# First attention of a two-layer block: one list of 16 steps, the mask on VectorE, the scaling of probabilities on ScalarE, and halves of heads exchanged by transfers

**Profile.** How to read it: one execution, slowest core, us unless ns; L and a number is a source line. 1 busy time by engine, 2 the same in 40 slices (tenths; PEclk the granted TensorE clock), 3 DMA queues, 4 the chain that set the end, 5 groups by cost and what they waited for, 6 DMA issues and landing times. The chain is left out here.

```text
span 1908.2 us, 25777 instructions
## 1 busy us (share of the span) xinstructions
PE 1639.1 (86%) x8600; PEld 1241.2 (65%) x8600; DVE 1232.5 (65%) x2288; ACT 774.2 (41%) x1684; POOL 498.2 (26%) x405
## 2 busy tenths in 40 slices
PE   6799998999889997999649999999497787788958
PEld 1577786777677786777446888876376444544647
DVE  5488876788588876888564455454725665766444
ACT  2354544454344543445222222221324654655241
POOL 0553423343153423332112222220450000000250
PEclk9899999999989999999858999999799998999879
DMA  5210101000010101000102222120200000000011
GB/s 193 61 45 12 50 1 37 25 29 23 3 50 12 45 7 34 18 1 1 46 5 74 88 60 88 49 66 1 57 10 1 1 1 1 1 1 1 23 61 45
DMA packets 34714, 63.28 MB, mean 33 GB/s; under 512 B 4621, under 2 KB 4621, under 8 KB 34595
## 3 DMA queue, kind: packets, MB, share of 16 engines
q1 hardware_dynamic: 33875, 61.70, 10.4%
q10 hardware_dynamic: 720, 0.06, 0.0%
HBM read 59.64 MB, written 2.11 MB: 32 GB/s over the span
## 5 line engine op out<-in xcount | busy, mean ns | idle before, releaser
L766 ACT ACTIVATE a_probs<-banks,a_negmax 128x128 f32<-128x128 f32 (+3 forms) x256 | 134.9, 528 | 229.0 <-DVE a_negmax L811 228.8
L607 POOL TENSOR_TENSOR a_turned<-a_by_cos,a_by_sin 128x512 f32<-128x512 f32 x80 | 104.0, 1300 | 377.4 <-DVE a_by_sin L798 377.2
L1517 ACT ACTIVATE a_stack_probs<-banks,a_negmax 128x128 f32<-128x128 f32 (+3 forms) x256 | 120.8, 524 | 114.1 <-DVE a_negmax L1569 113.0
L821 DVE TENSOR_SCALAR a_probs<-a_probs,a_rsum 128x128 f32<-128x128 f32 (+3 forms) x256 | 156.3, 611 | 9.0
L811 DVE TENSOR_REDUCE a_negmax<-banks 128x1 f32<-128x128 f32 (+3 forms) x256 | 122.0, 481 | 62.0 <-PE banks L698 59.4
L1436 PE MATMUL banks<-ident,a_stack_probs 128*128 128x128 f32 x640 | 104.4, 290 | 49.8 <-ACT a_stack_probs L1517 24.3
L1569 DVE TENSOR_REDUCE a_negmax<-banks 128x2 f32<-128x256 f32 (+3 forms) x128 | 105.0, 820 | 59.7 <-PE banks L1425 58.5
L826 DVE TENSOR_TENSOR a_pt_lo<-banks,a_pt_hi 128x512 fp32r<-128x512 f32 x160 | 109.4, 686 | 45.0 <-ACT a_pt_hi L776 43.5
L1025 POOL TENSOR_TENSOR e_w_lo<-e_raw,e_w_hi 128x512 fp32r<-128x512 f32 x54 | 72.2, 1358 | 251.8 <-ACT e_w_hi L1019 251.7
L798 DVE TENSOR_TENSOR a_by_sin<-a_plain,a_table 64x512 f32<-64x512 f32 x160 | 125.8, 786 | 2.2
L94 PE MATMUL banks<-a_wo_hi,a_o_hi 128*128 128x512 f32 x256 | 106.6, 416 | 23.8 <-issue 11.9
(11 more groups left out here) (263 smaller groups left out, 4381.5 us busy)
## 6 DMA issues: line engine op xcount, KB each, us to landing
a_raw<-in_chunks SPq DMA_DIRECT2D x72, 256.0 KB, 2.6
e_raw<-in_expert_chunks SPq DMA_DIRECT2D x54, 256.0 KB, 2.8
m_wmod<-in_wmod SPq DMA_DIRECT2D x6, 1024.0 KB, 12.5
m_wmod<-in_wmod SPq DMA_DIRECT2D x24, 256.0 KB, 3.6
p_raw<-in_l_chunks SPq DMA_DIRECT2D x12, 256.0 KB, 3.0
x_first<-in_x SPq DMA_DIRECT2D x8, 256.0 KB, 7.0
a_raw<-in_wv_chunks SPq DMA_DIRECT2D x8, 256.0 KB, 2.5
x<-in_x SPq DMA_DIRECT2D x8, 256.0 KB, 4.0
```

Source lines behind the costliest of these rows:

```text
L766: eng.activation(probs[:, unit % 2, h, 0:w], score_banks[n % 3][:, 0:w], ACT.Exp, bias=negmax[:, n % ring:n % ring + 1], accum_out=rowsum[ ...
L821: eng.tensor_scalar(p_, p_, rsum[:, n % ring:n % ring + 1], None, ALU.mult)\
L1517: act.activation(probs[:, s % 2 * 2 + i, row[u]:row[u] + (u + 1) * P], score_banks[:, n % 2 * 2 + i, 0:(u + 1) * P], ACT.Exp, bias=negmax[ ...
```

**Starting point.**

| what | value |
|---|---|
| time, median of 3 runs | 1908.33 us |
| the profiled execution, its own time | 1909.98 us |
| its span in the profile | 1908.2 us |
| share of the span that PE, DVE, ACT, POOL are busy | 86%, 65%, 41%, 26% |
| first attention, start of line 698's matmuls, first and last | 83.1 and 918.2 us |
| busy from 83 to 925 us: PE | 192.73 + 194.28 + 192.84 + 194.53 = 774.4 us of 842 |
| busy there: DVE | 162.73 + 164.07 + 161.14 + 162.62 = 650.6 us |
| busy there: ACT | 100.37 + 101.18 + 98.67 + 99.77 = 400.0 us |
| row maximum, line 811, DVE | 122.0 us in 256, mean 481 ns |
| exponential, line 766, ACT | 134.9 us in 256, mean 528 ns |
| cosine product, line 796, DVE | 62.0 us in 80, mean 776 ns |
| sine products, line 798, DVE | 125.8 us in 160, mean 786 ns |
| weight transfers of 256 KB in the first attention, issue to landing | 2.6 us |

**Task.**

```python
def _rotate_half(x):
    x1, x2 = jnp.split(x, 2, axis=-1)
    return jnp.concatenate([-x2, x1], axis=-1)
B, T, _ = x.shape
q = (x @ wq).reshape(B, T, H, HD).transpose(0, 2, 1, 3)
k = (x @ wk).reshape(B, T, KV, HD).transpose(0, 2, 1, 3)
v = (x @ wv).reshape(B, T, KV, HD).transpose(0, 2, 1, 3)
cos, sin = _rope_cos_sin(T)
q = q * cos + _rotate_half(q) * sin
k = k * cos + _rotate_half(k) * sin
...
scores = jnp.einsum('bhtd,bhsd->bhts', q, k) * (1.0 / np.sqrt(HD))
mask = jnp.tril(jnp.ones((T, T), dtype=bool))
scores = jnp.where(mask, scores, -jnp.inf)
att = jax.nn.softmax(scores, axis=-1)
out = jnp.einsum('bhts,bhsd->bhtd', att, v)
out = out.transpose(0, 2, 1, 3).reshape(B, T, H * HD)
return out @ wo
```

**Modification.** The four turns and their loop become one list of 16 steps, written out in full on every engine, with the same order inside a step. The mask matmul goes; VectorE adds a bf16 tile `shade` to the scores, and in the same instruction writes the negated sum to `probs` in SBUF and its row minimum to `negmax`. The exponential reads and writes `probs`, and a score bank is free once the maximum is taken. The multiplication by the inverse row sum goes from VectorE to ScalarE. The two half products with sines become one of 128 partitions, on a copy of the projected head whose halves two transfers have exchanged in SBUF; it comes 4 places late, not 3. The scores of the first row block are 128 columns wide, not 256, in both attentions. The result tile is no longer zeroed first; the first head of each batch is copied into it.

```diff
-    sin = np.concatenate([sin[:HD0 // 2], -sin[HD0 // 2:]], axis=0)
+    sin = np.concatenate([-sin[HD0 // 2:], sin[:HD0 // 2]], axis=0)
...
-STEPS = 2 * B
...
+STEPS = KV0 * B
+K_HEAD = REP
...
-        by_cos = sb("by_cos", [P, T])
-        by_sin = sb("by_sin", [P, T])
+        swapped = sb("swapped", [P, 2, T])
...
-                    eng.wait_ge(s_["exped"], tr.before("S") + max(n - 2, 0))
...
-                    width = max(2 * P, (u + 1) * P)
-                    q = [t[:, s % 2, h, u * P:(u + 1) * P] for t in qk]
-                    kk = [t[:, s % 2, REP, 0:width] for t in qk]
-                    bank = score_banks[n % 3]
-                    three_passes(eng, bank[:, 0:width], q, kk, 0, True, False)
-                    eng.matmul(bank[:, u * P:(u + 1) * P], g.eye16[:, :], g.mask[:, :], start=False, stop=True)\
-                       .then_inc(s_["scores"], 1)
...
-                    eng.activation(probs[:, unit % 2, h, 0:w], score_banks[n % 3][:, 0:w], ACT.Exp,
-                                   bias=negmax[:, n % ring:n % ring + 1],
-                                   accum_out=rowsum[:, n % ring:n % ring + 1]).then_inc(s_["exped"], 1)
...
-        def dve_turn(eng, tr):
-            lags = {"S": [("max", 1), ("norm", 3)], "T": [("lo", 1)], "PV": [("lo", 3)],
-                    "PROJ": [("rotate", 3)],
-                    "V": [("lo", 3)], "OUT": [("add", 4)]}
...
-                    half = HD0 // 2
-                    eng.tensor_tensor(by_cos[:, :], plain[:, slot, :], table[:, 0, :], ALU.mult)
-                    for a, z in ((0, half), (half, 0)):
-                        last = eng.tensor_tensor(by_sin[z:z + half, :], plain[a:a + half, slot, :],
-                                                 table[a:a + half, 1, :], ALU.mult)
-                    last.then_inc(s_["rotated"], 1)
...
-                    eng.tensor_reduce(negmax[:, n % ring:n % ring + 1], score_banks[n % 3][:, 0:(u + 1) * P],
-                                      AX_X, ALU.max, negate=True).then_inc(s_["maxed"], 1)
...
-                    eng.reciprocal(rsum[:, n % ring:n % ring + 1], rowsum[:, n % ring:n % ring + 1])\
-                       .then_inc(s_["rsummed"], 1)
-                    eng.wait_ge(s_["rsummed"], tr.done(*op))
-                    p_ = probs[:, unit % 2, h, 0:(u + 1) * P]
-                    eng.tensor_scalar(p_, p_, rsum[:, n % ring:n % ring + 1], None, ALU.mult)\
-                       .then_inc(s_["normed"], 1)
...
-            body(eng, Turn(-1, ahead=True))
-            body(eng, Turn(0))
-            with eng.Fori(1, PAIRS - 1) as it:
-                body(eng, Turn(it))
-            body(eng, Turn(PAIRS - 1, more=False))
...
+            def swap(op):
+                n, half = number(op), HD0 // 2
+                sync.wait_ge(*evacuated(op))
+                if n >= 2:
+                    sync.wait_ge(s_["roped"], n - 1)
+                for a, z in ((0, half), (half, 0)):
+                    sync.dma_start(swapped[z:z + half, n % 2, :], plain[a:a + half, n % 2, :])\
+                        .then_inc(swapped_in[n % 2], 16)
...
+            work = [(weights[c - RAW][0] + 1 if c >= RAW else 0, load, c) for c in range(len(weights))]
+            work += [(at + 1, swap, op) for at, op in enumerate(ops) if op[0] == "PROJ"]
+            for _, what, which in sorted(work, key=lambda x: x[0]):
+                what(which)
...
+            def rotate(op):
+                n = number(op)
+                pool.wait_ge(s_["rotated"], n + 1)
+                if n >= 2:
+                    pool.wait_ge(s_["qk_done"], n - 1)
+                pool.tensor_tensor(turned[:, n % 2, :], plain[:, n % 2, :], swapped[:, n % 2, :], ALU.add)\
+                    .then_inc(s_["roped"], 1)
...
+            def score(op):
+                _, s, u, h = op
+                n = number(op)
+                if n >= 3:
+                    pe.wait_ge(s_["maxed"], n - 2)
+                if u == 0:
+                    if h == 0:
+                        pe.wait_ge(s_["qk_done"], done("PROJ", s, K_HEAD))
+                    pe.wait_ge(s_["qk_done"], done("PROJ", s, h))
+                three_passes(pe, score_banks[n % 3][:, 0:(u + 1) * P], [t[:, s % 2, h, u * P:(u + 1) * P] for t in qk],
+                             [t[:, s % 2, K_HEAD, 0:(u + 1) * P] for t in qk], 0, True, True)\
+                    .then_inc(s_["scores"], 1)
...
+            def plain_copy(op):
+                n = number(op)
+                act.wait_ge(s_["proj_mm"], n + 1)
+                if n >= 2:
+                    act.wait_ge(s_["roped"], n - 1)
+                act.activation(plain[:, n % 2, :], mm_banks[bank_of(op)][:, :], ACT.Copy,
+                               scale=float(HD0) ** -0.5 if op[2] < REP else 1.0).then_inc(freed[bank_of(op)], 1)
...
+            def exponential(op):
+                _, s, u, h = op
+                n = number(op)
+                p_ = probs[:, unit_of(s, u) % 2, h, 0:(u + 1) * P]
+                act.wait_ge(s_["maxed"], n + 1)
+                act.activation(p_, p_, ACT.Exp, scale=-1.0, bias=negmax[:, n % ring:n % ring + 1],
+                               accum_out=rowsum[:, n % ring:n % ring + 1]).then_inc(s_["exped"], 1)
+
+            def normalise(op):
+                _, s, u, h = op
+                n = number(op)
+                p_ = probs[:, unit_of(s, u) % 2, h, 0:(u + 1) * P]
+                act.wait_ge(s_["rsummed"], n + 1)
+                act.activation(p_, p_, ACT.Copy, scale=rsum[:, n % ring:n % ring + 1]).then_inc(s_["normed"], 1)
...
+            lags = {"S": [("exp", 0), ("norm", 3)], "T": [("turned", 0)], "PV": [("out", 0)],
+                    "PROJ": [("copy", 0), ("high", 6)], "V": [("value", 0)]}
...
+            def rotate(op):
+                n = number(op)
+                dve.wait_ge(swapped_in[n % 2], (n // 2 + 1) * 32)
+                dve.tensor_tensor(swapped[:, n % 2, :], swapped[:, n % 2, :], table[:, 1, :], ALU.mult)
+                dve.tensor_tensor(plain[:, n % 2, :], plain[:, n % 2, :], table[:, 0, :], ALU.mult)\
+                   .then_inc(s_["rotated"], 1)
...
+            def mask_and_max(op):
+                _, s, u, h = op
+                n, w, unit = number(op), (u + 1) * P, unit_of(s, u)
+                dve.wait_ge(s_["scores"], n + 1)
+                if h == 0 and unit >= 2:
+                    s2, u2 = divmod(unit - 2, TT)
+                    dve.wait_ge(s_["turned_mm"], done("T", s2, u2, u2))
+                dve.tensor_tensor_reduce(out=probs[:, unit % 2, h, 0:w], in0=score_banks[n % 3][:, 0:w],
+                                         in1=g.shade[:, TT * P - w:], scale=-1.0, scalar=-NEG, op0=ALU.add,
+                                         op1=ALU.min, accum_out=negmax[:, n % ring:n % ring + 1])\
+                   .then_inc(s_["maxed"], 1)
+
+            def inverse(op):
+                n = number(op)
+                dve.wait_ge(s_["exped"], n + 1)
+                if n >= ring:
+                    dve.wait_ge(s_["normed"], n - ring + 1)
...
+                if s < B:
+                    dve.tensor_copy(y, bank[:, :]).then_inc(freed[bank_of(op)], 1)
...
+            lags = {"S": [("max", 1), ("inverse", 2)], "T": [("turned", 1)], "PV": [("out", 3)],
+                    "PROJ": [("rotate", 4)], "V": [("value", 3)], "OUT": [("add", 4)]}
...
-                w = max(2, u + 1) * P
+                w = (u + 1) * P
...
+        g.shade = sb("shade", [P, TT * P], BF16)
...
+                pool.affine_select(out=g.shade[:, (TT - 1) * P:], in_=g.shade[:, (TT - 1) * P:],
+                                   compare_op=ALU.is_ge, fill=NEG, base=0, pattern=[[-1, P]],
+                                   channel_multiplier=1).then_inc(g.ready, 1)
```

More of the change, by code:

```diff
@@ L356, with attention_order @@
 V_AT = ((1, 0), (1, 4), (2, 4), (3, 2))
-STEPS = 2 * B
-KINDS = ("S", "T", "PV", "O", "OUT", "PROJ", "V")
-def attention_order(more):
+STEPS = KV0 * B
+K_HEAD = REP
+def attention_order():
+    first = [("PROJ", 0, K_HEAD), ("PROJ", 0, 0), ("V", 0, 0, 0), ("PROJ", 0, 1), ("V", 0, 0, 1), ("PROJ", 0, 2),
+             ("V", 0, 0, 2), ("PROJ", 0, 3), ("V", 0, 0, 3)]
     ops = []
@@ L381, in attention_order @@
         extra = {}
-        if s + 1 < STEPS or more:
-            for x, at in zip((4, 0, 1, 2, 3), PROJ_AT):
+        if s + 1 < STEPS:
+            for x, at in zip((K_HEAD, 0, 1, 2, 3), PROJ_AT):
                 extra.setdefault(at, []).append(("PROJ", s + 1, x))
-        if s == 0 or (s == STEPS - 1 and more):
+        if s % 4 == 0:
             for t, at in enumerate(V_AT):
-                extra.setdefault(at, []).append(("V", 1 if s == 0 else 0, t))
+                extra.setdefault(at, []).append(("V", s // 4, 1, t))
+        if s % 4 == 3 and s + 1 < STEPS:
+            for t, at in enumerate(V_AT):
+                extra.setdefault(at, []).append(("V", s // 4 + 1, 0, t))
         for u in range(TT):
@@ L404, in attention_order, with weight_order @@
```

(118 more changed lines are left out.)

309 lines of the change are left out of this document (101 added, 208 removed).

**After the run.** New time over old: 1.0345, so slower.

The changed kernel takes 1975.16 us, the median of 4 runs (1969.44 to 1977.56), beside 1908.38 us before (1907.9 to 1909.39): 3.45% slower, ratio 1.0345, interval 1.0321 to 1.0368. That is 66.8 us more, and 59 us above the upper end of the predicted range. The profiled execution's span is 1974.6 us.

A forecast was written before the change was run, and what follows sets the result against it. TensorE was taken to bound the first attention; 33 (mask) + 12 (less waiting on VectorE) + 3 (joints, zeroing) - 12 (exchange of halves) = 36 us gained, to 1872 us, between 1835 and 1916 us.

The forecast's parts named there:

- What bounds the kernel: First attention: TensorE bounds, busy 194.28 of 210 us at clock 0.98; about 68 of 842 us idle.
- I count 12 us lost on TensorE: Rotary products waiting for a copy and two transfers hold up the probabilities behind them on VectorE: 12 us lost.
- The strongest way to the other side: Transfers queued behind weights, scaling delaying transposes, slower narrow score matmuls: about 50 us lost, near 1922 us; slower 0.20.
- one more place of lag, about 1.1 us: Rotary product one place later, about 1.1 us, set against an estimated 2.5 us for copy and two transfers.
- Dropping the loop's joints and the zeroing gives about 3 us.: Joints between the loop's turns and zeroing of the result tile: dropping them gains about 3 us.
- Mask 33 us: Mask matmuls in the first attention: each costs TensorE about 0.13 us, so dropping 256 gains 33 us.
- relief 12 us: TensorE's 35.7 us of waiting for the low part of the probabilities shrinks as VectorE loses work: 12 us back.
- The 128-column scores, counted as 0: Narrower first blocks halve 192 matmuls: 11 us if time goes with columns, perhaps nothing or a loss; counted 0.

**Why the prediction was wrong.**

The main cause of the measured outcome is the new rotary product: its halves come by transfers, and it is taken one place later in VectorE's fixed order (and two places later on GpSimd and ScalarE). Together these cost 124 us: with both undone and everything else changed, the kernel took 1850.7 us, and the changed kernel takes 1975.2 us. Either of the two is enough for much of the harm, and they do not add up. The later places alone bring 1850.7 to 1934.9 us, the transfers alone to 1974.2 us, and both together to 1975.2 us. The rest of the change gained about 59 us against before (1909.8 to 1850.7 us), and the difference of the two, 65 us, is the measured loss of 66.8 us within the noise between timings.

**What bounds the kernel.** This was right: TensorE is the engine to feed, and its idle time and clock decide. In the 790 us from 60 to 850 us TensorE was busy for 721.4 us at a granted clock of 0.98 in the kernel before. With the four turns made one list and nearly all else as before ("the list alone" from here on, 1863.8 us) it was busy for 751.7 us at 1.00. In the changed kernel it was busy for 680.4 us at 0.95; that one has fewer matmuls in all (8344 against 8600), but it is also slower.

**The failed step: "I count 12 us lost on TensorE" for the exchange.** At the old places the transfers alone cost 124 us (1850.7 to 1974.2 us), ten times that. The wait itself was sized about 1 us short: the prediction put about 2.5 us for the copy and both transfers. A transfer did land 2.3 us after its issue in the median, but the second is issued 0.50 us after the first, so 2.93 us pass from the copy's end to VectorE's product, with the copy's 0.60 us ahead of it. Far more wrong was what followed. The prediction did say that the probabilities are held up behind the wait, but gave no working for the 12 us. VectorE's order is fixed, and what counts is what stands behind the landing: a score's maximum, the low part of the probabilities, the low part of the output. In the changed kernel one landing held VectorE for 3.09 us and TensorE for 1.84 us, in a stretch of 790 us in which VectorE was busy for only 401 us. At the old places the transfers made VectorE stand 263 us, in front of 78 of 80 products. TensorE's idle time before the matmuls on the low part of the probabilities rose from 14.9 to 73.0 us and before those of the output projection from 16.1 to 45.0 us; these two add up to 87 us of idle time. The granted clock from 60 to 850 us went with it, from 0.98 to 0.95. The strongest way to the other side did name this wait, at over 2 us each, but with a chance of 0.20 for all that ended slower, and its 1922 us was 53 us short. It named transfers queued behind weights as one reason; in 75 of 80 cases the first transfer was issued within 0.3 us of the copy.

**The later place was taken for relief.** The prediction set "one more place of lag, about 1.1 us", against the landing. In itself it was the larger surprise: with no transfers at all, VectorE's place moved from 3 to 4 took the list alone from 1863.8 to 1966.5 us, and GpSimd's and ScalarE's moves brought it to 1999.1 us. One place further in the list lies between the two low parts of the transposed probabilities. About 2.1 us of rotary products that had filled VectorE's wait for ScalarE's high part now ran after that wait and in front of a part that TensorE needed. TensorE's idle time before those matmuls went from 20.3 to 85.9 us, and its clock in the stretch from 60 to 850 us from 1.00 to 0.96.

A second part of this cost is a meeting of VectorE and GpSimd. The sum on GpSimd starts as soon as the rotary products end, and at place 4 the next larger instruction on VectorE is the scaling. It then took 1.47 us for 384 columns and ended 0.23 us after the sum. In the list alone the same scaling began later in the sum and took 0.88 us, and with nothing beside it 0.42 us. Over the whole attention the scalings took 183.1 us in place of 151.4 us. The Trainium skill, "GPSIMD Engine Reference", section "Key points", says that GpSimd shares its SBUF interfaces with VectorE and contends with VectorE's instructions in a two-port mode or with two SBUF inputs. The trace of the list alone agrees on two SBUF inputs: a rotary product took 0.69 us alone and 1.6 us in the 15 of 160 that ran more than 0.2 us beside GpSimd, while the low part of the probabilities, which reads one input from PSUM, took 0.68 to 0.69 us either way. The scaling has one tensor input in SBUF, and no trace shows whether it runs in a two-port mode. How much of the 103 us this meeting makes was not separated. It is not all: with the scaling on ScalarE, so that no scaling stands behind the products on VectorE, the three later places still cost 84 us (1850.7 to 1934.9 us).

**"Dropping the loop's joints and the zeroing gives about 3 us."** This term was mis-sized by a factor of 16. The list alone gained 47.8 us (1911.5 to 1863.8 us). The cost of a joint is not its branch but the drained pipeline: the last block's transposes, products and output ran with nothing between them, TensorE was busy for 7.2 and 7.8 of 10 us in two windows there, and in the next 10 us the clock stood at 0.57. The three joints account for about 41 us, and the first score matmul comes 7 us sooner.

**Mask 33 us and relief 12 us.** The sum of the two, 45 us, was too high. Mask on VectorE, narrow blocks and scaling on ScalarE together took the list alone from 1863.8 to 1850.7 us, 13 us. The wait for the low part of the probabilities did shrink, from 20.3 to 14.9 us, but TensorE's wait in front of the transposes rose from 1.3 to 18.5 us, now for ScalarE's scaled probabilities. The gain lies in the middle: the fifth to eighth of 16 steps took 197.0 us in place of 204.5 us together, the ninth to twelfth 198.8 in place of 204.2 us, while the last step took 58.4 us in place of 53.2 us, for a reason that was not looked into. How much of the mask's 33 us arrived was not separated. The 128-column scores, counted as 0, gain an estimated 5 us by the spacing of their matmuls.

**Scaling on ScalarE.** This was no cause of the loss but a help, at the later places at least. With transfers it was worth 99 us (2074.4 to 1975.2 us) and without them 70 us (2005.0 to 1934.9 us), since it took work from the engine that stood in everybody's way. At the old places it was not tried by itself.

The interval of 1835 to 1916 us failed because the two large terms, plus 48 us and minus 124 us, were both put down as small ones. The first offset part of the second: had the joints been worth the 3 us put down for them, the miss would have been 45 us larger.

**What to carry to other kernels.**

Where every engine works off a fixed order, price a new wait by what stands behind it in that order and who needs that next, not by the engine's free time: here transfers in front of an engine that was half idle cost 124 us. Before moving a piece of work by one place, lay the two orders side by side and look at which wait it filled before and which part it now stands in front of. A loop whose turns drain their pipeline costs the drained work and the clock behind it, here about 14 us at each of three joints (41 us in all).

**What the runs showed that was not expected.**

One step of one number, VectorE's place 3 to 4 for 80 pieces of about 2.1 us, cost 103 us, about 1.3 us for each piece (103 / 80), in part by idle time and in part at a lower clock: 0.95 of full speed from 300 to 500 us where the list alone has 1.00.

The reciprocal of 128x1 makes VectorE wait when it is put one place earlier and directly behind the exponential: 142.5 us of standing in the changed kernel, 0.56 us for each of 256. What this alone costs TensorE was not measured; with the old places and no transfers the kernel had it too (123.7 us) and was the fastest of all.

Score matmuls of 128 columns gain little on those of 256 in this three-pass form: only the first of three follows sooner, at 0.06 us, the others at 0.11 us where the wider ones follow at 0.12 us. A bf16 mask matmul between them costs about 0.13 us although it shows as 0.23 us busy. The instruction that adds the mask, writes 128 to 512 columns to SBUF and takes the row minimum took VectorE 484 ns in the mean, where the row maximum before took 481 ns; an accumulator read of 0.08 us follows it.
